# A two-word-per-row transfer ahead of the first loads of ScalarE's queue

**Profiler page.** How to read it: one execution, slowest core, us unless ns; L and a number is a source line. 1 busy time by engine, 2 the same in 40 slices (tenths; PEclk the granted TensorE clock), 3 DMA queues, 4 the chain that set the end, 5 groups by cost and what they waited for, 6 DMA issues and landing times.

```text
span 111.5 us, 1928 instructions; the slowest of 8 cores (109.3 to 111.5 us)
## 1 busy us (share of the span) xinstructions
PE 104.5 (94%) x691; PEld 100.2 (90%) x691; DVE 84.6 (76%) x207; ACT 57.2 (51%) x103; POOL 6.7 (6%) x30
## 2 busy tenths in 40 slices
PE   6949999989979999999999999999999999999980
PEld 6928989879959999999989999999999999999970
DVE  6479499999999999999989999688966805422041
ACT  5241468969897999565316792684524032000000
POOL 6000000001001000008400000000000000000000
PEclk9995899999999999999999999999999999999999
DMA  3979989986600000400696450000040000040013
GB/s 71 205 194 294 287 252 330 300 291 209 239 3 0 6 0 0 141 0 0 193 303 254 195 188 3 6 0 0 0 188 0 0 6 0 0 188 0 0 52 136
DMA packets 5592, 12.64 MB, mean 113 GB/s; under 512 B 496, under 2 KB 2928, under 8 KB 5584
## 3 DMA queue, kind: packets, MB, share of 16 engines
q1 hardware_dynamic: 5296, 12.08, 33.4%
q10 hardware_dynamic: 288, 0.46, 2.0%
HBM read 10.44 MB, written 2.10 MB: 112 GB/s over the span
## 4 chain that ended last, share of the span: by engine, by line
PE 55%; DVE 26%; DMA 11%; issue 4%; ACT 2%; DVEq 0%
PE f1B L1326 11%; PE f2B L1326 11%; PE f0B L1326 9%; DVE WT L854 7%; DMA X<-early 6%; PE yB L1295 5%; DMA rows<-x 5%; PE h0B L1191 3%; PE qrB L1248 2%; DVE Y L896 2%; PE h1B L1191 2%; PE qrB L1268 2%; PE tB L1310 2%; DVE G L865 2%; DVE RR L890 2%
## 5 line engine op out<-in xcount | busy, mean ns | idle before, releaser
L1326 PE MATMUL f1B<-WT,YT 128*128 128x384 f32 x96 | 19.0, 339 | 0.0
L1326 PE MATMUL f2B<-WT,YT 128*128 128x384 f32 x96 | 18.8, 337 | 0.0
L1326 PEld LDWEIGHTS f2B<-WT,YT 128*128 128x128 f32 x96 | 16.6, 188 | 0.0
L1326 PEld LDWEIGHTS f1B<-WT,YT 128*128 128x128 f32 x96 | 16.5, 188 | 0.1
L1326 PE MATMUL f0B<-WT,YT 128*128 128x292 f32 x96 | 14.5, 299 | 0.2 <-DVE rows L935 0.2
L1326 PEld LDWEIGHTS f0B<-WT,YT 128*128 128x128 f32 x96 | 13.5, 188 | 0.5 <-issue 0.5
L1295 PE MATMUL yB<-G,RR 128*128 128x256 f32 x72 | 9.6, 282 | 0.0
L896 DVE SCALAR_TENSOR_TENSOR Y<-yB,d_all,mid 128x510 f32<-128x510 f32 x8 | 6.0, 746 | 4.1 <-PE yB L1295 3.8
L1295 PEld LDWEIGHTS yB<-G,RR 128*128 128x128 f32 x72 | 9.0, 189 | 0.0
L531 ACT ACTIVATE YT<-tB 128x512 fp32r<-128x512 f32 x8 | 4.8, 598 | 5.8 <-PE tB L1310 5.8
L536 ACT ACTIVATE zT<-tB 96x128 fp32r<-96x128 f32 x4 | 1.1, 268 | 11.5 <-PE tB L1333 11.5
(11 more groups left out here) (186 smaller groups left out, 207.3 us busy)
## 6 DMA issues: line engine op xcount, KB each, us to landing
rows<-x SPq DMA_DIRECT2D x4, 512.0 KB, 7.1
X<-early SPq DMA_DIRECT2D x3, 512.0 KB, 9.0
rows<-ffn_w SPq DMA_DIRECT2D x2, 768.0 KB, 15.4
stage<-ffn_w SPq DMA_DIRECT2D x2, 768.0 KB, 10.9
out<-rows SPq DMA_DIRECT2D x3, 512.0 KB, 2.6
stage<-ffn_w SPq DMA_DIRECT2D x2, 584.0 KB, 11.8
taps<-early SPq DMA_DIRECT2D x3, 128.0 KB, 7.2
stage<-lora_b SPq DMA_DIRECT2D x1, 384.0 KB, 3.2
```

The costliest lines, as they stand in the source:

```text
L1326: mm = pe.matmul(fB[r][:, 0:n], YT[:, j % 2, w, c, :], WT[:, m, c, n0:n0 + n], start=(k == 0), stop=(k == FP - 1))
```

**Timings so far.**

| what | value |
|---|---|
| time, median of 3 runs | 112.22 us (112.14 to 112.27) |
| the profiled execution's own time | 113.33 us |
| its span, slowest core | 111.5 us (cores: 109.3 to 111.5) |
| TensorE matmul busy | 104.5 us (94%) |
| VectorE busy | 84.6 us (76%) |
| ScalarE busy | 57.2 us (51%) |
| HBM read, written | 10.44 MB, 2.10 MB |

**Reference program.**

```python
def _layer(x, style, w, b, mw, mb, typ):
    s = style @ mw.T + mb
    weight = SCALE * w * s[:, None, :, None]
    demod = lax.rsqrt(jnp.sum(weight * weight, axis=(2, 3)) + EPS)
    weight = weight * demod[:, :, None, None]
    ...                      # conv same / up + blur / blur + down, plus bias
# out = the four layers on x (64, 64, 1024)
base_out = jnp.einsum('bth,oh->bto', out, W_up)
top1 = jnp.argmax(logits, axis=-1)     # logits = out @ gate_w.T + expert_bias
delta = ...                            # lora_B[top1] @ (lora_A[top1] @ out)
return x + base_out + delta
```

**Change tried.** A tile touched of 128 x 2 words and a semaphore l_touched are new. In begin(), ScalarE's queue first issues a transfer of columns 0 and 1 of each of the 128 rows of x_first0 into touched. Nothing waits for l_touched and nothing reads touched. The two transfers that were there follow unchanged.

```diff
+        touched = sb("touched", [P, 2])
...
-        l_mod, ..., l_w3, l_ytaps = sems("l_mod ... l_w3 l_ytaps")
+        l_mod, ..., l_w3, l_ytaps, l_touched = sems("l_mod ... l_w3 l_ytaps l_touched")
...
             def begin():
+                act.dma_start(touched[:], early_rows["x_first0"][:, 0:2]).then_inc(l_touched, 16)
                 act.dma_start(conv_w[:], early_rows["conv_sq"].rearrange("p (i c) -> p i c", i=L // 2)).then_inc(l_sq, 16)
                 act.dma_start(x_cols(0, 0)[:, 1:], early_rows["x_first0"]).then_inc(x0_landed[0], 16)
```

More of the change, by code:

```diff
@@ L182, in sems @@
             return [sem(n) for n in names.split()]
-        l_mod, l_sq, l_ends, l_lora, l_htab, l_qtab, l_late, l_w1, l_w3, l_ytaps = sems("l_mod l_sq l_ends l_lora l_htab l_qtab l_late l_w1 l_w3 l_ytaps")
+        l_mod, l_sq, l_ends, l_lora, l_htab, l_qtab, l_late, l_w1, l_w3, l_ytaps, l_touched = sems("l_mod l_sq l_ends l_lora l_htab l_qtab l_late l_w1 l_w3 l_ytaps l_touched")
         l_ffn = [sem(f"l_ffn{n}") for n in range(6)]
```

**After the run.** The edit cost 3.2% of the run time.

| what | before | after |
|---|---|---|
| time, median of 4 runs | 112.25 us (112.14 to 112.37) | 116.0 us (115.25 to 116.45) |
| ratio to before, 95% interval | | 1.0315 (1.0269 to 1.0361) |
| the profiled execution's own time | 113.33 us | 115.25 us |
| its spans, all cores | 109.3 to 111.5 us | 111.5 to 113.5 us |

The kernel became 3.2% slower. The medians are 3.75 us apart, some 13 times the loss of 0.28 us that was forecast (112.5 less 112.22); the profiled executions are 1.92 us apart. Ratios and intervals in this document use only executions in the faster of the chip's two states, so they can differ from the quotient of the medians beside them.

The account below looks back on a forecast made before the run. The prediction took the start to be bound by the arrival of the first x. Later issue +0.4, packets +0.15, time given back by SyncE's queue -0.2: about +0.3 us, or 112.5 us, range 110.9 to 113.1 us.

Parts of the forecast that it names:

- conv_w has room: Start of the kernel: conv_w, begun about 0.4 us later, still fits, since sums ended at 5.41 us and demod started at 6.62 us.
- a hope for x: Low transfer rates of 48 and 34 GB/s at the start mean a first-access wait can exist; without it x lands 0.5 us sooner.
- The delay of x: First x on ScalarE's queue: one more issue ahead makes it land 0.4 us later, which goes on to the end.
- the other queue: Transfers of SyncE's queue that get ahead meanwhile may give back 0.1 to 0.2 us of the delay of x.
- The 128 small packets: The added packets of 8 bytes at the start cost 0.1 to 0.2 us, an estimate.
- The rival, a gain from the early touch of x,: At the start, the touch takes a first-access wait from x, which lands 0.5 us sooner; chance of faster 0.33.
- The clock can't cost much more: TensorE's clock on the slowest core has fallen to the lower level already, so the downside is small; no size given.

**Why the prediction was wrong.**

**The main cause.** The added issue made ScalarE's queue begin conv_w 0.46 us later (1.52 us, not 1.06), and conv_w then took 5.8 us instead of 3.1 us to land. Its squares started at 7.35 instead of 4.17 us, the demodulation sums at 9.27 instead of 6.62 us, and the first convolution at about 10.5 instead of 8.34 us, on the slowest core of either profile. The proof is a run with no added transfer, in which a wait alone moved the issue of conv_w to 1.50 us and of x to 1.96 us: it was 2.6% slower than the kernel before (1.0258, interval 1.0188 to 1.0329), against 3.2% for the change itself (1.0315, interval 1.0269 to 1.0361). With the tiny transfer put behind conv_w and x, the squares were back at 4.21 us on the slowest core and the loss was gone (0.9865).

**The step that failed: "conv_w has room".** The prediction moved the landing of conv_w by the delay of its issue, about 0.4 us, and set that against a slack of 1.2 us (sums of the squares ended at 5.41 us, demodulation sums started at 6.62 us). The landing moved by 3.2 us instead: 1.06 + 3.1 us before, 1.52 + 5.8 us after. A start 0.46 us later put most of conv_w's transfer into a stretch in which the whole core moved 26 to 97 GB/s. The trace of the kernel before had shown such a stretch, at 48 and 34 GB/s. The prediction used it only as a hope for x and never asked what else would fall into it. It also read it a slice too early and as all busy: the two rates stand at 4.2 to 4.8 us, not at 3.9 to 4.5 us, and the DMA engines show 8 and then 2 tenths busy.

**The slack was smaller than it looked.** The scales s_all and their squares need nothing of conv_w, but stand behind the sums of the squares in VectorE's order. In the kernel after, s_all started 1.29 us behind the start of the squares (8.64 and 7.35 us). Before, it started at 5.98 us, so squares later than about 4.7 us would have pushed it back, and they started at 4.17 us: 0.5 us of slack where the prediction saw 1.2 us. A delay of 0.4 us would still have fitted. Once the squares were late, this order added to it without being the main part: the sums of the squares, which the demodulation sums need in any case, ended at 8.52 us, and the demodulation sums started at 9.27 us, 0.75 us behind them. No run changed that order.

**How the first convolution came to wait for conv_w.** It needs nothing of conv_w, but stands behind the demodulation sums in TensorE's order. On the slowest core after, its x had landed at 9.0 us and its table (made on ScalarE, behind the squares) was ready at 8.27 us, yet it started at 10.40 us. The start adds up from the two profiles. The demodulation sums were 2.65 us later. From them to the first convolution it took 1.13 us, where it had taken 1.72 us with the wait for x, so the convolution was 2.06 us later (10.40 against 8.34 us). The spans differ by 2.0 us (113.5 and 111.5 us). No run put the convolution ahead of the sums.

**The delay of x had the right sign and was under-sized.** With the tiny transfer between conv_w and x, so that only x was late, the loss was 1.1% (1.0108, interval 1.0045 to 1.0171), about 1.2 us where the sum had 0.3 us. That size is rough, as a run in which nothing started earlier than before measured 0.9865 on the same chip. The 0.1 to 0.2 us that the prediction hoped to get back from the other queue did not come: x took 7.0 us where it had taken 6.8 us. In the kernel after itself x landed at 9.0 us (issued at 2.00 us, 7.0 us under way), before the demodulation sums had begun, so it was no longer on the path.

**The 128 small packets** were put at 0.1 to 0.2 us. No run shows a price for them: 1.0252 with 128 packets read from one packed kilobyte, 1.0258 with a wait and no packet.

**The rival, a gain from the early touch of x,** did not happen. x took 7.0 us from issue to landing where it had taken 6.8 us.

**"The clock can't cost much more"** held for the slowest core of the profiled execution and is open for the median. From the start of the first convolution to the start of the second, that core took 5.37 us, and the slowest core before took 5.46 us. But the prediction did not see that late squares leave TensorE idle and that this costs clock on other cores. Idle from about 5.5 to 9.16 us, TensorE of core 1 dropped to the lower level until after 14 us, took 5.89 us over the same work and had a mean granted clock of 0.970, where the slowest core before had 0.983. Eight filler matmuls in that wait, on top of the change, brought its first convolution from 3.62 to 1.89 us. They also cut the time from the demodulation sums to the first convolution from 1.13 to 0.67 us. "TensorE: Matmul & The Clock Gate" of the Trainium skill, section "What's actually happening", gives two clock levels and says that how busy the array has been sets which one is granted. By that rule, this trace agrees: it shows 0.50 after the idle stretch, and 1.00 where fillers stood in it. How much of the median's 3.75 us is clock isn't settled. The two profiled executions differ by only 1.92 us (115.25 less 113.33), which the later start explains. The profiled execution before was 1.1 us above its median, and the one after 0.8 us below. The slowest core had a clock of 0.97 and a span of 114.1 to 114.7 us in each of the three other executions after; the clocks of the other executions before are not known.

**What stays open:** why transfers issued from about 1.5 us on move slowly until about 5 us. That h_tab overtakes conv_w is not it. With SyncE's queue held back so that the old order held, squares still started at 6.13 to 7.60 us on seven of eight cores. One pattern stands in the traces. The rate falls about when the transfers issued by 1.2 us have been moved. In the kernel after these are mod, h_tab and the tiny transfer, 267 KB, and the rate fell at 3.0 us on every core, with 272 to 301 KB moved. With SyncE's queue held back they are mod and the tiny transfer, 139 KB, and the rate fell at 2.4 us on seven cores, with 117 to 135 KB moved, and at 2.7 us on the eighth. So it may be that nothing issued later moves well until about 5 us; no run tests that, and none shows a reason.

**What to carry to other kernels.**

A late issue is not a late landing by the same amount. Where a core loads many things at once, look at the transfer rate around the new time of every transfer of that queue, and ask the same of the one with slack as of the one without. A small transfer placed first costs its issue (0.45 us here) to all behind it, so put it last. Measure a load's slack through the order of every engine behind it: independent work that stands behind the load's consumer shortens it (0.5 us here, not 1.2 us). Then ask what the wait does to TensorE's clock.

**What the runs showed of the hardware.**

The landing of a transfer depended on when it was issued far more than on its size. This table is from the slowest core of each kernel; landing is counted from the issue. "Wait only" has no added transfer, but ScalarE waits ahead of conv_w; in the last row the tiny transfer stays, and SyncE waits ahead of h_tab.

| kernel | conv_w (192 KB): issued, landed after | h_tab (128 KB): issued, landed after |
|---|---|---|
| before | 1.06 us, 3.1 us | 1.19 us, 4.2 us |
| after | 1.52 us, 5.8 us | 1.19 us, 2.3 us |
| wait only | 1.50 us, 5.8 us | 1.19 us, 2.9 us |
| SyncE's queue held back | 1.48 us, 5.4 us | 1.62 us, 5.5 us |

In these rows, what was issued by 1.2 us landed in 2.3 to 4.2 us, and what was issued from 1.48 us on took 5.4 us and more. Over all cores, conv_w took 2.8 to 4.0 us before and 4.9 to 6.2 us after; with SyncE's queue held back it took 4.6 to 6.1 us on seven cores and 3.5 us on one. The tiny transfer itself shows it best. Issued first, at 1.06 us, its 1 KB landed in 2.0 to 2.6 us; issued at 1.52 us, between conv_w and x, the same 1 KB took 4.5 to 5.8 us. It landed at 6.0 us or later, though conv_w, ahead of it in the queue, had landed by 4.8 us. "DMA: Bandwidth & Descriptors" of the Trainium skill, section "Issuing engines are not separate DMA queues", says that transfers begun by different engines run on the same 16 DMA engines and interleave. The trace agrees in so far as h_tab, untouched by the change, went from 4.2 to 2.3 us when conv_w began later; it does not account for the low rates. "HBM Reference" of the Trainium skill, section "Latency", puts a memory access at 0.2 us on average and at 2 us under high load. No run here shows whether that is the slow stretch.
